# Gathered rows scaled six windows ahead, and batch 1's value products moved behind the expert loop

## The diff under test

`scaled_rows` runs six windows ahead instead of four to five, and first in each step of VectorE's loop. Batch 1's scores and exponentials stay ahead of the loop, while its turned probabilities, value products and sums go behind it (`EARLY` is 1), with other PSUM banks. Base rows of batch 1 go into the loop, and the value bias is added four steps later. The logits' right-hand side is padded with zeros from 8 to 112 columns. `ranks` and `starts` come earlier in TensorE's queue, and the logits of batch 0 and ScalarE's copy of batch 1's turned rows change places with neighbours.

```diff
...
     WARMER = 4
+    WIDE = 112
     MID = N * K // 2
     LEAD = 4
-    EARLY = 2
+    EARLY = 1
     HB = B // 2
...
         wg = sb("wg", [H, E])
-        wgc = sb("wgc", [H, E])
+        wgc = sb("wgc", [H, WIDE])
         br_bc = sb("br_bc", [P, E])
...
         logit_ps = [bank[i][:, 0:HT * E].rearrange("p (t e) -> p t e", e=E) for i in (4, 7)]
+        wide_ps = [[bank[i][:, t * E:t * E + WIDE] for t in range(HT)] for i in (4, 7)]
         rank_ps = bank[6][:, 0:(NT + 2) * E].rearrange("p (t e) -> p t e", e=E)
...
         s_ps = [[bank[i][:, :].rearrange("p (t c) -> p t c", t=2) for i in two] for two in ((0, 1), (2, 3))]
-        pTa_ps, pTb_ps, pv_ps = [[tiles(i) for i in some] for some in ((4, 0), (6, 1), (2, 5, 7, 5))]
+        pTa_ps, pTb_ps, pv_ps = [[tiles(i) for i in some] for some in ((4, 4, 0, 4), (6, 6, 1, 6), (2, 5, 7, 2))]
         h_ps = [tiles(i) for i in (0, 1, 2)]
...
             v_.memset(ones[:, :], 1.0).then_inc(warm_ok, 1)
+            v_.memset(wgc[:, :], 0.0).then_inc(warm_ok, 1)
             v_.memset(csum[:, :], 0.0).then_inc(zeros_ok, 1)
...
                 dve.wait_ge(pT_t, b + 1)
-                v_.tensor_copy(pTb[0:CH, b % 2, :, :], pTb_ps[b % 2][0:CH, :, :]).then_inc(pTb_ok, 1)
+                v_.tensor_copy(pTb[0:CH, b % 2, :, :], pTb_ps[b][0:CH, :, :]).then_inc(pTb_ok, 1)
                 v_.reciprocal(pinv[:, b, :], psums[:, b % 2, :]).then_inc(pinv_ok, 1)
...
-            maxima(0)
-            maxima(1)
-            for b in range(EARLY):
-                for t in range(TB * b, TB * b + TB):
-                    last = based(t)
-                last.then_inc(base_dve, 1)
+            for b in range(HB):
+                maxima(b)
+                if b < EARLY:
+                    for t in range(TB * b, TB * b + TB):
+                        last = based(t)
+                    last.then_inc(base_dve, 1)
             take_values(0)
...
             scaled_rows(1)
-            probs_turned(1)
             scaled_rows(2)
-            scaled_rows(3)
+            for w in range(3, LEAD + 2):
+                scaled_rows(w)
             attended(0)
...
-                if step == 8:
+                if step == 12:
                     dve.wait_ge(vb_in, 16)
                     v_.tensor_tensor(vb_bc[:, :], vb_bc[:, :], vb_sb[:, :], ALU.add).then_inc(vadd_ok, 1)
-                if step == 9:
+                if step == 13:
                     dve.wait_ge(vadd_ok, 1)
...
                     dve.wait_ge(base_dve, B)
-                if 9 <= step < 9 + B:
-                    ts = of(step - 9)
+                if 13 <= step < 13 + B:
+                    ts = of(step - 13)
                     v_.tensor_tensor(acc[:, ts, :], acc[:, ts, :], vb_bc[:, :].unsqueeze(1).to_broadcast([P, TB, H]),
...
             relu_step(0)
-            attended(1)
             relu_step(1)
             gate_step(0)
-            scaled_rows(LEAD)
             for j in range(NP):
+                if j + LEAD + 2 < NW:
+                    scaled_rows(j + LEAD + 2)
                 if j + 2 < NP:
                     relu_step(j + 2)
-                if j + LEAD + 1 < NW:
-                    scaled_rows(j + LEAD + 1)
-                if j < NT - HT:
-                    last = based(HT + j)
+                if j < NT - TB * EARLY:
+                    last = based(TB * EARLY + j)
                     if j % TB == TB - 1:
...
             dve.wait_ge(c_ok, NT)
-            for b in range(EARLY, B):
-                maxima(b)
-            for b in range(EARLY, B):
-                probs_turned(b)
-            for b in range(EARLY, B):
-                attended(b)
+            probs_turned(1)
+            maxima(2)
+            maxima(3)
+            attended(1)
+            probs_turned(2)
+            probs_turned(3)
+            attended(2)
+            attended(3)
             dve.wait_ge(acc_ok, B)
...
                 act.wait_ge(wgc_t, 1)
-                a_.activation(wgc[:, :], wgc_ps, ACT.Copy).then_inc(wgc_ok, 1)
+                act.wait_ge(warm_ok, 3)
+                a_.activation(wgc[:, 0:E], wgc_ps, ACT.Copy).then_inc(wgc_ok, 1)
...
             xn_turned(0)
-            xn_turned(1)
             act.wait_ge(kqb_t, 1)
...
             act.wait_ge(kqb_ok, 2)
+            xn_turned(1)
             act.wait_ge(brow_t, 1)
...
                 act.wait_ge(pT_t, b + 1)
-                a_.activation(pTa[:, b % 2, :, :], pTa_ps[b % 2], ACT.Copy).then_inc(pTa_ok, 1)
+                a_.activation(pTa[:, b % 2, :, :], pTa_ps[b], ACT.Copy).then_inc(pTa_ok, 1)
...
             probs_turned(0)
-            probs_turned(1)
             window_turned(0)
...
-            for b in range(EARLY, B):
-                act.wait_ge(pinv_ok, b - 1)
-                exps(b)
-            probs_turned(EARLY)
+            probs_turned(1)
+            act.wait_ge(pinv_ok, 2)
+            exps(2)
+            exps(3)
+            probs_turned(2)
             act.wait_ge(y_out, 16 * NP)
...
                               yt[:, TB * b + TB // 2:TB * b + TB, :, :]).then_inc(yk_in[b], 16)
-            probs_turned(EARLY + 1)
+            probs_turned(3)
...
             def logits(b):
+
                 pe.wait_ge(xr_act, b + 1)
...
                 for i in range(TB):
-                    last = t_.matmul(logit_ps[b // HB][:, TB * (b % HB) + i, :], xT[:, b, i * P:(i + 1) * P], wgc[:, :], start=True, stop=True)
+                    last = t_.matmul(wide_ps[b // HB][TB * (b % HB) + i], xT[:, b, i * P:(i + 1) * P], wgc[:, :], start=True, stop=True)
                 last.then_inc(logit_t, 1)
...
                     pe.wait_ge(ctot_ok, 1)
+                elif b == 3:
+                    pe.wait_ge(pTa_ok, 2)
+                    pe.wait_ge(pTb_ok, 2)
                 for i in range(TB):
-                    t_.transpose(pTa_ps[b % 2][:, i, :], prob[:, b % 2, i, 0:P], ident[:, :])
-                    last = t_.transpose(pTb_ps[b % 2][0:CH, i, :], prob[:, b % 2, i, P:WIN], ident[:, :])
+                    t_.transpose(pTa_ps[b][:, i, :], prob[:, b % 2, i, 0:P], ident[:, :])
+                    last = t_.transpose(pTb_ps[b][0:CH, i, :], prob[:, b % 2, i, P:WIN], ident[:, :])
                 last.then_inc(pT_t, 1)
...
                     pe.wait_ge(nmax_ok, 3)
-                elif b == 1:
-                    pe.wait_ge(v_act, 2)
+                elif b == 3:
+                    pe.wait_ge(nmax_ok, 7)
                 for i in range(TB):
...
             t_.transpose(w2T_ps, w2_sb[:, :], ident[:, :]).then_inc(w2T_t, 1)
+            logits(0)
             turn_rows(3)
...
             t_.transpose(cols_ps, rows[:, :], ident[0:NR, 0:NR]).then_inc(cols_t, 1)
-            logits(0)
             logits(1)
...
             turn_xn(1)
+            ranks(0)
+            ranks(1)
             pe.wait_ge(brows_in, 16)
             t_.transpose(brow_ps, brows[:, :], ident[0:E * FC, 0:E * FC]).then_inc(brow_t, 1)
-            ranks(0)
+            starts()
             hidden(1)
-            ranks(1)
             keys(0)
-            starts()
             queries(0)
...
             turn_probs(0)
-            turn_probs(1)
             turn_window(0)
...
                 else:
-                    pe.wait_ge(acc_ok, EARLY) if j == 1 else pe.wait_ge(pTb_ok, 1)
+                    pe.wait_ge(v_act, 2) if j == 1 else pe.wait_ge(pTb_ok, 1)
                 for c in range(FC):
...
-            attend(1)
-            pe.wait_ge(pTa_ok, EARLY)
             pe.wait_ge(nmax_ok, 4)
...
             turn_window(2)
-            pe.wait_ge(pTb_ok, EARLY)
             pe.wait_ge(v4_ok, 1)
...
-            for b in range(EARLY, B):
-                scores(b)
-            turn_probs(EARLY)
-            turn_probs(EARLY + 1)
-            attend(EARLY)
-            attend(EARLY + 1)
+            turn_probs(1)
+            scores(2)
+            scores(3)
+            attend(1)
+            turn_probs(2)
+            turn_probs(3)
+            attend(2)
+            attend(3)
```

## The computation

```python
# attention: 65-wide sliding window inside each batch
h = relu(xn @ nm_w1 + nm_b1); m = h @ nm_w2 + nm_b2
q, k, v = m @ q_w + q_b, m @ k_w + k_b, m @ v_w + v_b
att = softmax(q . k over the window / sqrt(128)) @ v
# experts: 8 of them, the best 2 of each row (y is xn normalised again, with gamma and beta)
probs = softmax(y @ Wr + br); scores, idx = top_k(probs, 2)
full[e] = relu(y @ W1[e] + b1[e]) @ W2[e] + b2[e]
c[e] = relu(b1[e]) @ W2[e] + b2[e]
moe = y_in + sum over the two of scores * (full[idx] - c[idx] + sum of all c)   # y_in is xn
out = x + att + moe
```

## The kernel as it stood

| | |
|---|---|
| time, median of 3 runs (lowest to highest) | 181.72 us (178.8 to 184.29) |
| the profiled execution: its time, its span | 181.41 us, 179.6 us |
| busy PE / DVE / ACT / POOL | 141.1 / 117.7 / 87.9 / 90.4 us |
| chain that ended last, by engine | PE 55%, DVE 25%, issue 9%, ACT 3% |

### Profiler output for the unedited kernel

The page is one execution under the profiler, slowest core; times in us unless marked ns, Lnnn a source line. Parts: engine busy times, 40 slices in busy tenths (PEclk is TensorE's granted clock), DMA queues, the critical chain, the costliest instruction groups (busy, mean ns, idle before and its releaser), DMA issues.

```text
span 179.6 us, 3920 instructions
## 1 busy us (share of the span) xinstructions
PE 141.1 (79%) x1012; PEld 120.3 (67%) x1012; DVE 117.7 (66%) x470; ACT 87.9 (49%) x230; POOL 90.4 (50%) x105
## 2 busy tenths in 40 slices
PE   7899799979949687686776777776787999996900
PEld 7797447769938566475664766666566899995900
DVE  7968098397464756657877466554746758966494
ACT  2771682764143545445555354553545556649100
POOL 7776941777777776004777733323232354653000
PEclk9975999999987999999999999999999999999995
DMA  5790014994254454333434433342443446001955
GB/s 162 204 191 5 5 5 94 298 335 135 59 163 119 111 173 120 84 96 84 144 98 134 131 99 113 86 131 65 90 128 92 127 151 209 23 22 44 330 181 175
DMA packets 19696, 22.53 MB, mean 125 GB/s; under 512 B 4629, under 2 KB 11593, under 8 KB 19676
## 3 DMA queue, kind: packets, MB, share of 16 engines
q1 hardware_dynamic: 16528, 16.97, 34.8%
q0 software_dynamic: 2272, 4.27, 8.3%
q10 hardware_dynamic: 876, 1.06, 1.7%
HBM read 19.10 MB, written 4.69 MB: 132 GB/s over the span
## 4 chain that ended last, share of the span: by engine, by line
PE 55%; DVE 25%; issue 9%; ACT 3%; DVEq 2%; DMA 2%; SPq 1%; ACTq 0%
PE bank L1167 24%; DVE xn L706 11%; PE bank L1181 6%; PE bank L1081 5%; DVE xg L620 4%; PE bank L970 2%; DMA x_sb<-in_L_attn_x_dram 2%; DVEq L706 2%; PE bank L976 2%; PE bank L1074 2%; PE bank L1075 2%; ACT prob L877 2%; DVE acc L775 2%; PE bank L983 2%; PE bank L1049 1%
## 5 line engine op out<-in xcount | busy, mean ns | idle before, releaser
L378 POOL DMA_INDIRECT ysel<-tmp,pidx x39 | 40.1, 1028 | 52.4 <-ACT tmp L930 36.3
L706 DVE TENSOR_SCALAR xn<-bank,minb,nmaxb 128x128 f32<-128x128 f32 x117 | 40.8, 404 | 38.8 <-PE bank L1167 38.7
L1167 PE MATMUL bank<-xgT,w1c 128*128 (+1 forms) x312 | 44.9, 288 | 4.5 <-ACT xgT L887 2.4
L1167 PEld LDWEIGHTS bank<-xgT,w1c 128*128 128x128 f32 x312 | 38.6, 195 | 9.9 <-issue 9.9
L1181 PE MATMUL bank<-W2s,xn 128*128 x312 | 41.5, 277 | 0.0
L1181 PEld LDWEIGHTS bank<-W2s,xn 128*128 128x128 f32 x312 | 38.4, 194 | 0.2 <-issue 0.2
L373 POOL DMA_INDIRECT xg<-zd,gidx x32 | 30.5, 953 | 15.6 <-issue 9.4
L901 ACT ACTIVATE xn<-bank,b1T 128x128 f32<-128x128 f32 x39 | 14.3, 367 | 34.6 <-PE bank L1167 34.6
L1081 PE MATMUL bank<-ident,xg 128*128 128x128 f32 x32 | 10.5, 328 | 19.5 <-DVE xg L620 18.9
L1081 PEld LDWEIGHTS bank<-ident,xg 128*128 128x128 f32 x32 | 4.5, 140 | 25.1 <-DVE xg L620 24.2
L887 ACT ACTIVATE xgT<-bank,cols 128x128 f32<-128x128 f32 x32 | 14.6, 456 | 12.4 <-PE bank L1081 12.4
(11 more groups left out here) (184 smaller groups left out, 199.2 us busy)
## 6 DMA issues: line engine op xcount, KB each, us to landing
w1c<-in_L_ffn_W_dram SPq DMA_DIRECT2D x39, 256.0 KB, 2.9
x_sb<-in_L_attn_x_dram SPq DMA_DIRECT2D x4, 256.0 KB, 3.6
zd<-in_L_attn_x_dram SPq DMA_DIRECT2D x1, 1024.0 KB, 8.8
xgT<-ysel SPq DMA_DIRECT2D x4, 256.0 KB, 5.2
xgT<-ysel ACTq DMA_DIRECT2D x4, 256.0 KB, 6.5
out_dram<-acc SPq DMA_DIRECT2D x3, 256.0 KB, 2.3
ysel<-tmp,pidx POOLq DMA_INDIRECT x39
xg<-zd,gidx POOLq DMA_INDIRECT x32, 3.1
```

Source lines behind the costliest of these rows:

```text
L378: g.indirect_dma_start(ysel[:, :], bass.IndirectOffsetOnAxis(ap=pidx[:, j:j + 1], axis=0), ys[:, j, :], None, bounds_check=K * N - 1, oob_ ...
L706: last = v_.tensor_scalar(hT[:, j % 4, c, :], h_ps[j % 3][:, c, :], minb[:, bias_of(j, c)], nmaxb[:, bias_of(j, c)], ALU.add, ALU.max)
L1167: last = t_.matmul(h_ps[j % 3][:, c, :] if c < FC - 1 else last_ps(j), w1c[:, j % 4, c * P:(c + 1) * P], xgT[:, bass.ds(window_of(j, known ...
```

## Measured

New time over old: 0.794, so faster.

| | before | after |
|---|---|---|
| time, median (lowest to highest) | 181.08 us (178.8 to 184.29) | 142.62 us (142.17 to 143.37) |
| ratio, 95% interval | | 0.794 (0.786 to 0.803) |
| profiled execution: time, span | 181.41, 179.6 us | 142.71, 140.9 us |
| busy PE / DVE / ACT / POOL | 141.1 / 117.7 / 87.9 / 90.4 us | 125.2 / 116.1 / 85.5 / 91.9 us |
| chain by engine | PE 55%, DVE 25%, issue 9% | PE 82%, DVE 10%, issue 3% |

In the kernel after, `first` is L1174, `second` L1188, the turn of a window L1089, the rectifier L709, the scaling L623, the constant sums L729.

What follows compares the result with a forecast made beforehand. The prediction took the ring of rectifier, scaling and turn to bound the loop step, then VectorE and TensorE nearly equally: 181.7 - 27.4 (loop) - 4 (ahead) + 2.5 (behind) = 152.8 us, predicted as 153 us, between 149 and 159 us.

Steps and rivals of the forecast that it cites:

- that ring: Loop steps turning a window: scaling waits behind a rectifier needing TensorE's products, TensorE's next turn needs that scaling; 3.13 us a step.
- the price of a loop step: 28 loop steps with a window to turn: 3.13 us falls to 2.15 us each, giving back 27.4 us.
- nearly equal partners: Loop step after the change: TensorE needs about 1.9 us, VectorE an estimated 2.0 to 2.3 us.
- About 4 us less: Ahead of the loop: base rows, turns, batch 1's value products and sums leave; two more scaled windows cost 0.6 us.
- The wide logits I count as nothing: Padded logits: no time gained or lost, as their stage looks bound by weight loads.
- 2 to 3 us more: Behind the loop: batch 1's turns precede the scores; its products and sums partly fill TensorE's softmax wait; 2 to 3 us longer.
- The rival: Loop: ScalarE's copies or VectorE's waits for gathered rows keep 3.13 us, about 183 us; chances 0.04 within 2%, 0.02 slower.

## Looking back

### Why the prediction missed: the mechanism was right, the step was over-priced

The prediction said 153 us, 149 to 159, and the kernel takes 142.62 us. The main cause of the gain is the one it named: TensorE's turn of a window waited in all 28 such steps for VectorE, which scaled the window only behind a rectifier that itself waited for TensorE's products (18.9 us of waits, one every step). Scaling further ahead (one step earlier, and ahead of that rectifier, so that the row hangs on a product two steps older) cuts that ring. With this part alone in the old kernel the time is 145.1 us, 0.805 of the kernel before, where the whole change reaches 0.794: 19.5 of the 20.6 per cent. The waits are only part of what it gives back: TensorE's turn and first product behind each wait took 0.33 and 1.17 us and now take 0.11 and 0.89.

- **The failed step: the price of a loop step.** The prediction estimated 2.0 to 2.3 us for VectorE's work in a step and took 2.15 as the new pace ("With 2.15 us, 28 steps give back 28 x (3.13 - 2.15) = 27.4 us"). The loop gave back 33.4 us, and 6.0 us of the 10 us missed are here: 4.7 us because the new step is 1.98 us, 1.2 us because the old one is 3.17 us in the mean of all 28 and not the 3.13 us read from two. TensorE's own queue sets the step: turn 0.11, two products of 0.89 each, plus a wait every eighth step. VectorE without the constant sums (7.1 us of busy time less in the loop) left the step at 1.97 us and the time at 142.3 us.
- **Why 2.15 was too much.** That the two engines become "nearly equal partners" came true: VectorE is busy 53.17 of the loop's 55.49 us, TensorE 54.54. But the prediction added busy times of groups of instructions, and the records of neighbours overlap. In the changed kernel the scaling is recorded with 0.34 us and the rectifier behind it starts 0.26 us after it; three rectifiers recorded with 0.40 us each take 0.96 us until the next instruction starts. The Trainium skill, "VectorE: DVE Perf Modes", section "The DRAIN you can't avoid", says that the next instruction waits until the pipe is empty, and that one which is not held starts earlier; the 0.26 us here agree with the second half of that. In the kernel before, in the 17 steps that the prediction read, VectorE's groups add up to 37.5 us, 2.2 us a step; with overlaps counted once VectorE was busy 33.74 us there, 1.98 us a step:

```profile
84.00:137.00 53.00, 39.17 (x281) 32.79 (x280) 33.74 (x109) 26.66 (x68) 25.39 (x25) 1.00 0.40 111
```

- **Why VectorE's long steps did not count.** In 12 steps of the changed loop VectorE took 2.17 us each against TensorE's 1.97, and its rectifier fell from 0.19 to 2.46 us behind the product it reads; then it caught up at 1.79 us a step. The distance gained lets the short steps make up for the long ones: with the scaling moved ahead of the rectifier but one window less in hand, TensorE's steps over that stretch took 2.23 us.
- **"About 4 us less" ahead of the loop:** it was 7.4 us (first product of the loop's steady part at 45.65 instead of 53.02 us). The work that left the stretch from the value products to the loop was priced nearly rightly: that stretch is 3.6 us shorter. The other 3.75 us lie ahead of it, where the prediction counted nothing: TensorE begins the value products at 32.88 instead of 36.63 us.
- **"The wide logits I count as nothing":** by time that was nearly right, but they do act on the clock. In the kernel before the granted clock fell to 0.50 (1.2 GHz) from about 11 to 18 us, behind and within 8-column logits, with TensorE recorded busy 2.00 of every 2 us; with 112 columns it stayed at 1.00. Going back to 8 columns in the changed kernel brought the fall back, for a shorter time, and took 143.46 us, 0.8 us more by the medians and no difference by the ratios. The Trainium skill, "TensorE: Matmul & The Clock Gate", Part 1, lists the lower clock as the state of an idle TensorE; here it fell with no idle time recorded from 8 us on, so the trace does not agree. With the ranks, which were moved up too and which the prediction does not mention, back at their old place the kernel took 144.3 us. What exactly makes up the 3.75 us is open: both undone together was not run.
- **"2 to 3 us more" behind the loop:** right, 2.05 us (19.15 to 21.20 us).
- **The rival (another ring keeps 3.13 us, 183 us)** did not come: after the change TensorE waits 1.2 us in 55.5 us, and neither ScalarE's copies nor gathered rows hold it.

### What to carry to other kernels

Where two engines with in-order queues feed each other in a loop, look for a wait that occurs once in every step and ends on work queued behind the consumer's own last product; one more step of distance or an earlier place in the queue removes it, here 1.2 us in each of 28 steps. Each half alone left 2.10 and 2.03 us instead of 1.98, so a little more distance than the mean step needs pays when one engine's steps are uneven. A wait cut gives back more than its own length where the work behind it also ran slower (20.1 us of waits, 33.4 us of time). Price the step that remains by the slowest engine's own queue, from start to start in the trace, or by busy time with overlaps counted once (here 1.98 us a step for VectorE); sums over groups of instructions charge overlapping neighbours twice (2.2 us).

### What the runs showed of the hardware that was not expected

TensorE's clock halved while TensorE was recorded busy without a pause, behind a row of matrix products with an 8-column moving side. It did so in all three profiled executions with 8 columns (0.50 at 14 to 16 us in the kernel before, in that kernel with the scaling alone moved, and with 8 columns in the changed kernel), and in none of the five with 112 columns (1.00 from 8 to 20 us). The 112-column products are as many and hardly longer: 275 ns recorded in the median against 256 ns. And an engine that hardly ever waits is not thereby the bottleneck: VectorE waited 1.8 us in 55.5 us, and taking 7.1 us of its work away shortened the 28 steps by 0.4 us.
